# TensorE's program without waits that its other waits already cover

**Trace summary.** How to read it: one execution, slowest core, us unless ns; L and a number is a source line. 1 busy time by engine, 2 the same in 40 slices (tenths; PEclk the granted TensorE clock), 3 DMA queues, 4 the chain that set the end, 5 groups by cost and what they waited for, 6 DMA issues and landing times.

```text
span 1692.9 us, 59960 instructions
## 1 busy us (share of the span) xinstructions
PE 1581.3 (93%) x24668; PEld 1247.4 (74%) x24668; DVE 1533.0 (91%) x2860; ACT 1231.1 (73%) x2300; POOL 1484.2 (88%) x1591
## 2 busy tenths in 40 slices
PE   6864799999999999999999999999999999999985
PEld 2342577887788777788877888878888877888773
DVE  6997899999999999999999999999999999999954
ACT  4012577887878878878788788787887888878863
POOL 3955998999999999999999999999998999999932
PEclk9987799999999999999999999999999999999997
DMA  5000111211212111212111211111211111211111
GB/s 158 0 1 3 29 35 51 67 47 31 58 55 58 58 41 46 63 36 70 55 40 36 67 56 57 43 46 43 70 49 50 58 43 31 71 43 43 35 33 34
DMA packets 48206, 80.76 MB, mean 48 GB/s; under 512 B 13428, under 2 KB 32258, under 8 KB 47810
## 3 DMA queue, kind: packets, MB, share of 16 engines
q1 hardware_dynamic: 47938, 76.94, 16.0%
HBM read 25.80 MB, written 1.05 MB: 16 GB/s over the span
## 4 chain that ended last, share of the span: by engine, by line
PE 64%; POOL 20%; issue 4%; ACT 2%; DVE 1%; POOLq 0%; DVEq 0%; ACTq 0%
PE PS L1040 13%; PE PS L1108 9%; PE PS L1221 7%; PE PS L1071 6%; PE PS L1025 6%; PE PS L1054 6%; POOL kq L930 6%; PE PS L1027 5%; PE PS L1026 5%; POOL kq L894 4%; POOL kq L897 4%; POOL sqr L902 3%; PE PS L1210 3%; PE PS L1059 2%; PE PS L1022 1%
## 5 line engine op out<-in xcount | busy, mean ns | idle before, releaser
L930 POOL TENSOR_TENSOR kq<-kq,inv 128x512 f32<-128x512 f32 x384 | 395.0, 1050 | 12.6 <-DVE inv L1452 10.1
L894 POOL TENSOR_TENSOR kq<-kq,kq_sin 128x512 f32<-128x512 f32 x192 | 250.4, 1304 | 37.8 <-DVE kq_sin L1426 37.8
L1426 DVE TENSOR_TENSOR kq<-PS,turn_tab 128x1024 f32<-128x1024 f32 x192 | 233.7, 1217 | 31.1 <-issue 14.9
L902 POOL TENSOR_TENSOR sqr<-sqr 128x512 f32<-128x512 f32 x192 | 242.7, 1282 | 6.2 <-ACT sqr L1256 5.7
L897 POOL TENSOR_TENSOR kq<-kq,kq_sin 128x512 f32<-128x512 f32 x192 | 246.5, 1284 | 0.0
L1298 ACT ACTIVATE pT<-PS 64x512 f32<-64x512 f32 x384 | 227.4, 592 | 21.4 <-PE PS L1040 14.0
L1025 PE MATMUL PS<-w_hi,x_hi 128*128 128x512 f32 x492 | 228.4, 464 | 11.5 <-ACT sqr L1256 11.4
L1426 DVE TENSOR_TENSOR kq_sin<-PS,turn_tab 128x1024 f32<-128x1024 f32 x192 | 233.1, 1214 | 0.0
L1256 ACT ACTIVATE sqr<-PS 128x512 f32<-128x512 f32 x384 | 207.7, 599 | 25.0 <-DVE kq_sin L1426 24.9
L1040 PE MATMUL PS<-ident,kq 128*128 128x128 f32 x1536 | 213.6, 275 | 2.4 <-ACT pT L1298 1.0
L1040 PEld LDWEIGHTS PS<-ident,kq 128*128 128x128 f32 x1536 | 178.3, 141 | 48.5 <-issue 25.7
(11 more groups left out here) (152 smaller groups left out, 3553.7 us busy)
## 6 DMA issues: line engine op xcount, KB each, us to landing
vs<-vn SPq DMA_DIRECT2D x96, 384.0 KB, 3.7
vs<-vn SPq DMA_DIRECT2D x94, 128.0 KB, 3.4
wkq<-in_Wqkv SPq DMA_DIRECT2D x12, 512.0 KB, 5.5
rope_in<-in_rope SPq DMA_DIRECT2D x48, 128.0 KB, 3.7
w_v<-in_Wqkv SPq DMA_DIRECT2D x6, 512.0 KB, 5.7
w_o<-in_Wo SPq DMA_DIRECT2D x6, 512.0 KB, 5.9
w<-in_W SPq DMA_DIRECT2D x6, 341.0 KB, 5.4
X<-in_x SPq DMA_DIRECT2D x2, 512.0 KB, 4.8
```

The source lines that it names most:

```text
L894: nc.gpsimd.tensor_tensor(whole[:, :, 0:HALF], whole[:, :, 0:HALF], sines[:, :, HALF:DH], ALU.add)
L902: nc.gpsimd.tensor_tensor(part[:, :, 0:HALF], part[:, :, 0:HALF], part[:, :, HALF:DH], ALU.add).then_inc(done, 1)
L930: nc.gpsimd.tensor_tensor(part, part, by.unsqueeze(2).to_broadcast([P, 8, DH]), ALU.mult).then_inc(hat, 1)
L1426: return nc.vector.tensor_tensor(dst, src, wide(turn_tab[a.par][:, n, c, :]), ALU.mult)
```

**Starting point.**

| | before |
|---|---|
| median of 3 runs | 1696.12 us (1693.49 to 1696.28) |
| the profiled execution, its own time | 1694.73 us |
| span of the profiled execution | 1692.9 us |
| TensorE (PE) busy | 1581.3 us (93%) |
| weight loads (PEld) busy | 1247.4 us (74%) |
| VectorE (DVE) busy | 1533.0 us (91%) |
| GpSimd (POOL) busy | 1484.2 us (88%) |
| ScalarE (ACT) busy | 1231.1 us (73%) |
| chain of work that ended last | PE 64%, POOL 20%, issue 4% |

**Reference program.**

```python
for i in range(DEPTH):          # DEPTH = 6, HEADS = 16, DIM_HEAD = 64, WINDOW = 32
    x = attn_layer(shift_tokens(x), Wqkv[i], q_scale[i], k_scale[i], Wo[i]) + x
    x = ffn_layer(shift_tokens(x), ln_g[i], ln_b[i], W1[i], b1[i], W2[i], b2[i]) + x

def attn_layer(x, Wqkv, qs, ksc, Wo):
    q, k, v = heads(split(x @ Wqkv))
    q, k = l2norm(q) * qs, l2norm(k) * ksc
    q = q * cos * scale + rotate_half(q) * sin * scale
    k = k * cos * inv + rotate_half(k) * sin * inv
    return merge(local_attention(q, k, v)) @ Wo     # windows of 32 queries, 64 keys

def ffn_layer(x, g, bln, W1, b1, W2, b2):
    a, gate = split(layernorm(x) * g + bln @ W1 + b1)
    return a * gelu(gate) @ W2 + b2
```

**Modification.** Only TensorE's program changes. Waits are dropped, are kept for the first tile or pair of a layer alone, or are put at another place; no matrix product, tile or other engine's instruction changes. In one place the wait for the second half of the keys becomes one for the second half of the queries, which GpSimd writes right after it, and the waits ahead of the queries' own transposes go. `WARM_UP` is a constant that nothing uses. By the code, a usual tile loses about 17 waits and a pair 6 more, so about 20 a tile.

```diff
             def weights_ready(a, n):
+
+                if a.index % (2 * POS) not in (0, (2, 3, 2)[n]):
+                    return
                 if whole_weights(a, n):
...
             def values(o, squared):
-                pe.wait_ge(pt_out, o.index * 2 + 2)
                 for h2 in range(PAIRS):
...
+                halves_later = a.live and a.lag(4).live and not whole_weights(a, 0)
+
                 def turn_queries(j):
-                    pe.wait_ge(q_hat, t.index * 2 + 1 + j)
                     if j == 0:
+                        if not halves_later:
+                            pe.wait_ge(q_hat, t.index * 2 + 1)
                         wait(pe, pt_out, t.index * 2)
...
                     weights_ready(a, 0)
-                    wait(pe, k_squared, a.index * 2)
-                    wait(pe, k_turned, a.index)
+                    if not a.lag(4).live:
+                        wait(pe, k_squared, a.index * 2)
...
                 if t.live:
-                    pe.wait_ge(k_hat, t.index * 2 + 1)
+                    if not halves_later:
+                        pe.wait_ge(k_hat, t.index * 2 + 1)
...
                     if j == 0:
-                        wait(pe, q_squared, a.index * 2)
-                        wait(pe, q_turned, a.index)
+                        if not a.lag(5).live:
+                            wait(pe, q_squared, a.index * 2)
                         weights_ready(a, 1)
...
                     pe.wait_ge(xm_ready, f.pair + 1)
-                    wait(pe, x_ready, f.pair + POS)
-                    normed = a.back(1)
-                    if normed.live:
-                        pe.wait_ge(norm_ready, normed.pair + 1)
...
                 if t.live:
-                    pe.wait_ge(k_hat, t.index * 2 + 2)
+                    pe.wait_ge(q_hat, t.index * 2 + 2)
                     pe.wait_ge(tk_out, t.index * 2 + 1)
...
-                    pe.wait_ge(init, INIT)
+                    if t.index == 0:
+                        pe.wait_ge(init, INIT)
...
                     pe.wait_ge(k_squared, so_far(a.lag(-1)) * 2)
-                    pe.wait_ge(k_turned, so_far(a.lag(-1)))
...
-                    pe.wait_ge(w2_in, (g.layer + 1) * 32)
-                    pe.wait_ge(u_ready, g.pair + 1)
+                    if g.pos == 0:
+                        pe.wait_ge(w2_in, (g.layer + 1) * 32)
...
-                    pe.wait_ge(q_turned, so_far(a.lag(-1)))
+                    if not t.live:
+                        pe.wait_ge(pt_out, o.index * 2 + 2)
                     values(o, so_far(a.lag(-1)) * 2)
...
-                    pe.wait_ge(w1_in, (f.layer + 1) * 16)
+                    if f.pos == 0:
+                        pe.wait_ge(w1_in, (f.layer + 1) * 16)
...
-                    pe.wait_ge(wo_in, (w.layer + 1) * 16)
+                    if w.pos == 0:
+                        pe.wait_ge(wo_in, (w.layer + 1) * 16)
```

More of the change, by code:

```diff
@@ L50 @@
 SMALL_LOADED = 16 * (2 + 2 + 2 + 2 * NCH + 1)
+WARM_UP = 0
 X_READY = POS + TILES // 2
```

**Estimate beforehand.** The prediction took TensorE to bound the kernel, by up to 69 us over 48 pairs before VectorE takes over. Its only counted gain was 8 us at the value products: 1696 - 8 = 1688 us, range 1668 to 1698.

**Effect.** Change in run time: -1.1%.

The changed kernel took 1677.36 us (median of 4 runs, 1674.5 to 1681.02) against 1694.87 us of the kernel before (median of 4, 1693.49 to 1696.28). The ratio is 0.989, with a 95% interval of 0.9876 to 0.9903: faster by 17.5 us, where 8 us were forecast.

What follows compares the result with a forecast made beforehand.

Steps and rivals of the forecast that it cites:

- TensorE limits the steady pair of tiles: Steady pair of tiles: TensorE busy for all 30.16 us, VectorE 28.73, GpSimd 28.62; shortening TensorE's program gains up to 1.43 us a pair.
- most dropped waits cost nothing where they stand: Ahead of query and key projections and hidden layer: TensorE's program runs far enough ahead, so dropping waits there gains nothing.
- the gain would come from the products of probabilities and values: Weight loads of these products: 21.9 us standing still in 85 places, at most 25 us over 96 tiles; a third goes, 8 us.
- nothing more need be put on other places: Waits after the scores: said to lie similarly to those of the value products, but given no further gain.
- the second half of the key transposes, which now waits for the queries, might be held up by GpSimd: Key transposes: GpSimd behind by 1 us in a tenth of the tiles would give about 1706 us; held unlikely.
- The sign of the prediction: Whole kernel: faster by over 0.2% at chance 0.60, within 0.2% at 0.33, slower by over 0.2% at 0.07.

**Why the prediction missed the size, and where its reason failed.**

**The main cause.** The kernel became faster by 17.5 us (1694.87 to 1677.36) because TensorE no longer pauses inside its score blocks (128 short matmuls of keys and queries, and their 128 weight loads, for each tile) for the next piece of its own instruction stream. From tile 4 to tile 94 the time fell by 18.8 us in the profiled executions, and 18.0 of that lie between successive matmuls of the score blocks, where no wait of the program stands. The stream comes in packets of 16.4 KB, one for each 256 instructions; a block runs 256 instructions in 1.27 us, and in the blocks that paused the program went on 2.3 to 2.9 us after the packet had started. In the kernel before, 35 of the 38 score blocks that had the end of a piece in their last third paused, 0.6 us each, 21 us in all.

**Two things had to come together.** With all waits kept, and the ends of the pieces led past those places by 672 additional instructions (products of probabilities and values computed twice), the kernel took 1685.19 us, 12 us less than the 1697.51 us of the kernel before, measured beside it. One pause was left, of 1 us. With the waits dropped, and the ends of the pieces put back to where they had been by 1132 such instructions, only 3 of some 38 blocks paused (1.7 us). With the waits dropped and the ends moved late into over 90 blocks by 64 additional instructions, ten blocks paused (10 us). So it takes both to make the pauses common: an end of a piece late in a score block, and standalone waits (waits that are instructions of their own in TensorE's program) ahead of it, with which the packet starts later. The change removed both: it drops the waits, and as a side effect the length of its program leaves the ends of the pieces at the third to fifteenth matmul of nearly every block. Either removal takes away most of the pauses.

**Pieces and packets.** The Trainium skill ("Runtime: NRT & Kernel Launch", section "Instruction fetch mechanics") says that an engine's program is streamed in blocks of 16 KiB, 256 instructions, the next being fetched while the current one runs, and that crossing a boundary is mostly hidden. This trace agrees on the size (198 packets, 3.24 MB); in the score blocks of the kernel before the crossing was not hidden (35 pauses, 21 us).

With the waits standing by themselves the packet of a paused block began 1.85 us before it was needed (median); without them, and with the ends of the pieces late in the blocks, it mostly began about 6 us before. The Trainium skill ("Advanced Engine Details and Errata", section "Sequencer Loop") says that the sequencer pushes an engine's instruction into a queue, where it waits for its semaphores. No run here shows that queue, or how a standalone wait passes it.

**Point by point.**
- That TensorE limits the steady pair of tiles, so that its idle time is the kernel's: held. Between tiles 4 and 94 the pauses removed (18.0 us) and the time gained (18.8 us) are the same to within 1 us. The other 3 us of the 21 lie in tiles 1 to 3 and the last two, and there less came of it: the scores of tile 4 begin at 247.6 us in the changed kernel and at 245.7 in the one before.
- That most dropped waits cost nothing where they stand: held, and more strongly than the prediction had it. 1141 instructions of 51 ns went, 58 us of TensorE's program, and outside the score blocks 0.8 us came of it.
- That the gain would come from the products of probabilities and values (8 us, a third of the 25 us that their weight loads stand still with no releaser shown): this step failed. These loads stood still for 21.9 us from 300 to 1600 us before and 21.7 after. "Issue" was read there as the cost of the waits just ahead, without a row that showed it to be so.
- That nothing more need be put on other places: this failed too. The forecast named the waits behind the scores and put nothing on them, and had no term at all for the scores, where the gain was (18.0 us). The trace before already showed a pause in the midst of a score block, 0.94 us with no wait near it; a stop that no wait can explain asks for a cause other than waits.
- That the second half of the key transposes, which now waits for the queries, might be held up by GpSimd: it was so a little, 3.0 us in two places over the whole kernel against 0.8 us before.
- The sign of the prediction was right for a wrong reason, so by luck; 1677.36 us lies inside the range of 1668 to 1698 us, but the gain is more than twice the 8 us, and it came from a place that the forecast left out.

**What stays open.** Two of the dropped waits, the last ones ahead of the scores (for the queries' second half and for the constants), brought 13.3 us when dropped alone: 1684.2 us against 1697.49. In every late packet of the kernel before that can be followed, the packet began 0.61 to 1.55 us after the last of them had ended. Why the packet starts later with a wait that was true already isn't shown by any run here, nor how the remaining waits share the rest.

**What to carry to other kernels.**

Idle time put down to "issue" in the midst of a run of short instructions need not be the cost of a wait: count the engine's instructions modulo those of an instruction packet (256 here), and see whether the stops fall on one count. Where an engine is the limit and a stretch of its program outruns the packets (here 256 instructions in 1.27 us, against 2.3 us or more from a packet's start to going on), it is worth trying to keep standalone waits out of the stretch ahead of it, by dropping those that others cover. An edit that adds or takes instructions moves these stops, so a small change of time after such an edit may come from the shift; moving the program by some harmless instructions helps to tell the two apart (64 more made the changed kernel about 5 us slower, 128 more did not).

**What the runs showed of the hardware that was not expected.**

- TensorE's program arrives in packets of 16.4 KB for 256 instructions, each of which took 0.88 to 1.47 us to move in the kernel before. In the 33 paused blocks that can be followed the program went on 2.31 us after the packet's start at the earliest.
- A standalone wait took 51 ns on TensorE (its usual record), and yet 1141 of them had almost no price where they stand: outside the score blocks 0.8 us came of dropping them.
- Adding instructions can speed a kernel up: 672 more, with about 9 us of additional products of probabilities and values, made the kernel before 12 us faster (1697.51 to 1685.19 us).
